# Moving 120 columns of z into the router's low product, copying the bias rows on ScalarE, splitting x in four

## The diff under test

- The low half of x times the high part of the router's weights was a product of 136 columns; it now also takes the first 120 columns of M's high part, which lies beside the router's in memory (tile MR), so 256 columns. The z products of the low half of x then do columns 120 to 511 alone, 392 columns, for all 8 tiles and 4 chunks.
- ACT copies the 120 riding columns out of PSUM, DVE adds the bias to them; ACT copies the bias into the other 392 columns of each tile. The bias is loaded later.
- x is loaded and split in four pieces; the splitting of half 1 lies behind that of M's first banks.
- ACT and DVE split u of half 1 before they do the square of m tile 3 and the finish of tile 3.
- Several tiles share room: gt and u lie in fold, the bias rows in fold_f, the squares in x0_f.

```diff
-            sp.dma_start(x0_f[:], x_0).then_inc(x0_in, 16)
-            sp.dma_start(x1_f[:], x_1).then_inc(x1_in, 16)
+            for i, chunks in enumerate(CHUNKS):
+                sp.dma_start(x0_f[:, chunks], x_0[:, chunks]).then_inc(x0_in[i], 16)
+            for i, chunks in enumerate(CHUNKS):
+                sp.dma_start(x1_f[:, chunks], x_1[:, chunks]).then_inc(x1_in[i], 16)
...
+            sp.wait_ge(lo_done, split_no("inA 3"))
+            sp.dma_start(bias_b, ffn_b.partition_broadcast(P)).then_inc(bias_in, 16)
...
+            def z_ride_out(half):
+                act.wait_ge(lo_done, split_no("inA 3"))
+                act.wait_ge(hl_summed, half + 1)
+                act.activation(z_bias[:, half * HT:(half + 1) * HT, 0:RIDE],
+                               ps[:, HL_BANK[half]:HL_BANK[half] + HT, 2 * HL:2 * HL + RIDE],
+                               ACT.Copy).then_inc(z_ride_done, 1)
+
+            def bias_rows(half):
+                act.wait_ge(bias_in, 16)
+                act.activation(z_bias[:, half * HT:(half + 1) * HT, RIDE:O],
+                               bias_b[:, RIDE:O].unsqueeze(1).broadcast_to([P, HT, O - RIDE]),
+                               ACT.Copy).then_inc(rows_done, 1)
...
-            split_hi(x0[:, HI], x0_f[:], x0_in)
-            split_hi(x1[:, HI], x1_f[:], x1_in)
-            for bank in range(FOLD_BANKS):
+            split_hi(x0[:, HI, CHUNKS[0]], x0_f[:, CHUNKS[0]], x0_in[0])
+            split_hi(x0[:, HI, CHUNKS[1]], x0_f[:, CHUNKS[1]], x0_in[1])
+            split_hi(x1[:, HI, CHUNKS[0]], x1_f[:, CHUNKS[0]], x1_in[0])
+            for bank in range(HT):
+                M_high(bank)
+            split_hi(x1[:, HI, CHUNKS[1]], x1_f[:, CHUNKS[1]], x1_in[1])
+            for bank in range(HT, FOLD_BANKS):
                 M_high(bank)
...
             hl_high_low(0)
+            z_ride_out(0)
             exp_margin(0)
             hl_high_low(1)
+            z_ride_out(1)
             exp_margin(1)
+            bias_rows(0)
             gated_high(0)
+            bias_rows(1)
...
+            u_high(1)
             square_m(3)
-            u_high(1)
...
+            def add_ride_bias(half):
+                tiles = slice(half * HT, (half + 1) * HT)
+                dve.wait_ge(bias_in, 16)
+                dve.wait_ge(z_ride_done, half + 1)
+                dve.tensor_tensor(z_bias[:, tiles, 0:RIDE], z_bias[:, tiles, 0:RIDE],
+                                  bias_b[:, 0:RIDE].unsqueeze(1).broadcast_to([P, HT, RIDE]),
+                                  ALU.add).then_inc(z_bias_done, 1)
...
-            split_lo("x0", x0[:, LO], x0_f[:], x0[:, HI])
-            split_lo("x1", x1[:, LO], x1_f[:], x1[:, HI])
-            for bank in range(FOLD_BANKS):
+            split_lo("x0 first", x0[:, LO, CHUNKS[0]], x0_f[:, CHUNKS[0]], x0[:, HI, CHUNKS[0]])
+            split_lo("x0 last", x0[:, LO, CHUNKS[1]], x0_f[:, CHUNKS[1]], x0[:, HI, CHUNKS[1]])
+            for bank in range(HT):
+                M_low(bank)
+            split_lo("x1 first", x1[:, LO, CHUNKS[0]], x1_f[:, CHUNKS[0]], x1[:, HI, CHUNKS[0]])
+            M_low(HT)
+            split_lo("x1 last", x1[:, LO, CHUNKS[1]], x1_f[:, CHUNKS[1]], x1[:, HI, CHUNKS[1]])
+            for bank in range(HT + 1, FOLD_BANKS):
                 M_low(bank)
...
+            add_ride_bias(0)
             gated_low(0)
+            add_ride_bias(1)
...
+            u_low(1)
             finish(3)
-            u_low(1)
...
-                        pe.matmul(ps[:, bank, 0:2 * HL].rearrange("p (s c) -> p s c", s=2),
-                                  x_part(half, HI, k, cols), route[:, k, :, :],
+                        pe.matmul(ps[:, bank, 0:2 * HL], x_part(half, HI, k, cols), MR[:, k, 0:2 * HL],
                                   start=(k == 0), stop=False, skip_group_check=True)
-                        mm = pe.matmul(ps[:, bank, 0:HL], x_part(half, LO, k, cols), route[:, k, HI, :],
+                        mm = pe.matmul(ps[:, bank, HL:2 * HL + RIDE], x_part(half, LO, k, cols),
+                                       MR[:, k, HL:2 * HL + RIDE],
                                        start=False, stop=(k == KC - 1), skip_group_check=True)
...
-                return pe.matmul(ps[:, Z_BANKS[t % 3], :], lhs, M[:, k, j, 0:O],
-                                 start=(k == 0 and (i, j) == PRODUCTS[0]), stop=(k == KC and (i, j) == PRODUCTS[-1]))
+                cols = slice(RIDE, O) if k < KC and (i, j) == (LO, HI) else slice(0, O)
+                return pe.matmul(ps[:, Z_BANKS[t % 3], cols], lhs, M_part(k, j, cols),
+                                 start=(k == 0 and (i, j) == PRODUCTS[0]), stop=(k == KC and (i, j) == PRODUCTS[-1]),
+                                 skip_group_check=True)
```

More of the change, by code:

```diff
@@ L38, in lora_ffn_kernel @@
     R = ER // E
+    RIDE = 120
     LANG_AT, P_AT = KC * HL, KC * HL + NT
@@ L45, in lora_ffn_kernel @@
     HI, LO = 0, 1
+    CHUNKS = (slice(0, KC // 2), slice(KC // 2, KC))
     PRODUCTS = ((HI, HI), (HI, LO), (LO, HI))
@@ L70, in lora_ffn_kernel @@
     SPLITS = ["out0_inB 0", "out 0", "inA 0", "out0_inB 1", "out 1", "inA 1", "out0_inB 2", "out 2", "inA 2",
-              "out0_inB 3", "out 3", "inA 3", "route", "x0", "x1", "B"]
+              "out0_inB 3", "out 3", "inA 3", "route", "x0 first", "x0 last",
+              "x1 first", "x1 last", "B"]
     LAST_COLS = (slice(0, O // 2), slice(O // 2, O))
@@ L90, in lora_ffn_kernel @@
         x_out = sb("x_out", [P, NT, D], F32)
-        bias_b = sb("bias_b", [P, O], F32)
         fold = sb("fold", [P, KC, 2, 2 * W], F32R)
-        route = sb("route", [P, KC, 2, HL], F32R)
         x0 = sb("x0", [P, 2, KC, HALF], F32R)
@@ L99, in lora_ffn_kernel @@
         pB = sb("pB", [P, 2, O], F32R)
-        M = sb("M", [P, FC, 2, W], F32R)
-        gt = sb("gt", [P, 2, 2, HALF], F32R)
+        MR = sb("MR", [P, FC, 2 * HL + 2 * W], F32R)
+        gt = fold[:, 0].rearrange("p s c -> p (s c)")[:, 0:4 * HALF].rearrange("p (h s c) -> p h s c", h=2, s=2)
+        u = fold[:, 1].rearrange("p s c -> p (s c)")[:, 0:4 * HALF].rearrange("p (h s c) -> p h s c", h=2, s=2)
         blocks = sb("blocks", [P, 2, Q, HT, BLK], F32)
@@ L105, in lora_ffn_kernel @@
         gt_f = sb("gt_f", [P, 2, Q, HT, BLK], F32)
-        u = sb("u", [P, 2, 2, HALF], F32R)
         experts = sb("experts", [P, E], F32)
@@ L125, in lora_ffn_kernel @@
         gated = sb("gated", [P, HT, ER], F32)
+        fold_room = fold_f[:].rearrange("p k c -> p (k c)")
+        z_bias = fold_room[:, 0:NT * O].rearrange("p (t o) -> p t o", t=NT)
+        bias_b = fold_room[:, NT * O:(NT + 1) * O]
         z_b = sb("z_b", [P, 3, O], F32)
-        square = fold_f[:, 0:2, 0:O]
+        square = x0_f[:, 0:2]
         norm2 = sb("norm2", [P, NT, 2], F32)
@@ L142, in lora_ffn_kernel @@
         route_landed = sem("route_landed")
-        x0_in = sem("x0_in")
-        x1_in = sem("x1_in")
+        x0_in = [sem(f"x0_in{i}") for i in range(2)]
+        x1_in = [sem(f"x1_in{i}") for i in range(2)]
         xt_in = [sem(f"xt_in{h}") for h in range(2)]
@@ L159, in lora_ffn_kernel @@
         hl_summed = sem("hl_summed")
+        z_ride_done = sem("z_ride_done")
+        z_bias_done = sem("z_bias_done")
+        rows_done = sem("rows_done")
         gate_step = sem("gate_step")
@@ L197, in by_block, with M_part @@
             return tokens.rearrange("p (t i c) -> p i t c", t=HT, c=BLK)
+        ROUTE_LO, ROUTE_HI = MR[:, 0:KC, 0:HL], MR[:, 0:KC, HL:2 * HL]
+        def M_part(b, part, cols):
+            at = 2 * HL + part * W
+            return MR[:, b, at + cols.start:at + cols.stop]
         @block.sync
@@ L211, in _ @@
             sp.dma_start(route_f[:], route_in).then_inc(route_landed, 16)
-            sp.dma_start(x0_f[:], x_0).then_inc(x0_in, 16)
-            sp.dma_start(x1_f[:], x_1).then_inc(x1_in, 16)
+            for i, chunks in enumerate(CHUNKS):
+                sp.dma_start(x0_f[:, chunks], x_0[:, chunks]).then_inc(x0_in[i], 16)
+            for i, chunks in enumerate(CHUNKS):
+                sp.dma_start(x1_f[:, chunks], x_1[:, chunks]).then_inc(x1_in[i], 16)
             sp.dma_start(B_f[:], ffn_B).then_inc(B_in, 16)
-            sp.dma_start(bias_b[:], ffn_b.partition_broadcast(P)).then_inc(bias_in, 16)
             x_rows = x_tok.rearrange("(t p) d -> p t d", p=P)
@@ L258, in hl_high_low @@
                     act.wait_ge(hl_summed, 1)
-                act.activation(hl_part[:], ps[:, HL_BANK[half]:HL_BANK[half] + HT, HL:2 * HL],
+                act.activation(hl_part[:], ps[:, HL_BANK[half]:HL_BANK[half] + HT, 0:HL],
                                ACT.Copy).then_inc(hl_part_done, 1)
+            def z_ride_out(half):
[9 more added lines that the diff above has]
+                               ACT.Copy).then_inc(rows_done, 1)
             def exp_margin(half):
@@ L270, in M_high @@
                     cols, at = (COLS_A, 0) if bank < FC else (COLS_B, b_at(b))
```

(44 more changed lines are left out.)

## What the kernel has to compute

```python
# layer 1: base product plus a LoRA over the two best experts
logits = x @ Wr.T + bias_of_language          # 8 columns
h      = x @ A                                # 128 columns
gates  = softmax over the two largest logits
x1     = x @ W.T + 2.0 * (h * gates) @ B
# layer 2
z = x1 @ V + b
u = x1 @ C                                    # 128 columns
m = (u * p) @ G
gamma = min(0.5 * norm(z) / (norm(m) + 1e-6), 1)
out = x + z + gamma * m
```

## Where the time went without the edit

| what | before |
|---|---|
| median of 3 runs | 77.32 us |
| the profiled execution's own time | 77.52 us |
| its span | 75.7 us |
| PE busy | 69.2 us (91%) |
| DVE busy | 45.0 us (59%) |
| ACT busy | 33.1 us (44%) |
| POOL busy | 11.1 us (15%) |
| mean granted TensorE clock | 0.979 |
| one fold product of 256 columns (L505), own record | 292 ns |
| ACT conversion of half of x, 2048 columns (L253) | 1.92 us |
| ACT busy from 33 to 36 us, and from 36 to 40 us | 0.20 us, 0.63 us |
| ACT turns gated h of half 0 into its high part (L276) | starts at 38.09 us |

### Its profile

How to read it: one execution, slowest core, us unless ns; L and a number is a source line. 1 busy time by engine, 2 the same in 40 slices (tenths; PEclk the granted TensorE clock), 3 DMA queues, 4 the chain that set the end, 5 groups by cost and what they waited for, 6 DMA issues and landing times.

```text
span 75.7 us, 1051 instructions
## 1 busy us (share of the span) xinstructions
PE 69.2 (91%) x366; PEld 59.0 (78%) x366; DVE 45.0 (59%) x123; ACT 33.1 (44%) x75; POOL 11.1 (15%) x13
## 2 busy tenths in 40 slices
PE   5989999999999999999999999999999999999200
PEld 2359999999989999888888888888888688888000
DVE  0057239917999968998830663154691936339860
ACT  6356239586999031301030266735608151290400
POOL 1000000000000000000000297005106051240630
PEclk9999999999999999999999999999999999999965
DMA  0899999999991000030432200003033040302504
GB/s 11 275 301 347 372 430 435 413 291 344 384 375 58 3 0 0 4 120 34 131 138 66 72 0 0 0 0 138 0 143 138 0 147 0 138 0 77 200 0 139
DMA packets 5669, 10.85 MB, mean 143 GB/s; under 512 B 544, under 2 KB 2336, under 8 KB 5408
## 3 DMA queue, kind: packets, MB, share of 16 engines
q1 hardware_dynamic: 5664, 10.78, 39.6%
HBM read 8.16 MB, written 2.62 MB: 142 GB/s over the span
## 4 chain that ended last, share of the span: by engine, by line
PE 56%; DMA 16%; SPq 6%; issue 6%; DVE 5%; ACT 3%; POOLq 2%; POOL 2%; DVEq 1%
PE ps L557 32%; DMA x_f<-x 16%; PE ps L578 9%; PE ps L547 8%; PE ps L605 5%; DVE x L349 3%; PE ps L550 3%; ACT x L253 3%; POOLq L77 2%; POOL x_out L247 2%; SPq L210 1%; SPq L208 1%; SPq L207 1%; SPq L206 1%; DVE z_b L428 1%
## 5 line engine op out<-in xcount | busy, mean ns | idle before, releaser
L557 PE MATMUL ps<-M,x 128*128 128x512 f32 x96 | 23.0, 390 | 0.0
L557 PEld LDWEIGHTS ps<-M,x 128*128 128x128 f32 x96 | 17.9, 188 | 3.7
L247 POOL TENSOR_TENSOR x_out<-x_out,z_b 128x512 f32<-128x512 f32 x8 | 10.8, 1358 | 60.8 <-DVE z_b L428 60.8
L349 DVE TENSOR_TENSOR fold<-fold_f,fold 128x384 fp32r<-128x384 f32 (+1 forms) x12 | 6.7, 599 | 7.8 <-ACT fold L253 7.8
L497 PE MATMUL ps<-fold 128*128 128x384 f32 x60 | 10.9, 334 | 0.0
L286 ACT ACTIVATE fold_f<-z_b 128x512 f32<-128x512 f32 x7 | 4.4, 631 | 13.7 <-DVE z_b L428 13.6
L497 PEld LDWEIGHTS ps<-fold 128*128 128x128 f32 x60 | 10.3, 188 | 0.0
L505 PE MATMUL ps<-fold 128*128 128x256 f32 x60 | 8.6, 292 | 0.3 <-ACT fold L253 0.3
L505 PEld LDWEIGHTS ps<-fold 128*128 128x128 f32 x60 | 7.8, 192 | 1.2 <-ACT fold L253 0.9
L253 ACT ACTIVATE fold<-fold_f 128x384 fp32r<-128x384 f32 (+1 forms) x12 | 6.2, 554 | 5.5 <-DMA fold_f<-w_fold 5.3
L547 PE MATMUL ps<-route,x 128*128 128x272 f32 x32 | 7.7, 336 | 0.1
(11 more groups left out here) (52 smaller groups left out, 64.3 us busy)
## 6 DMA issues: line engine op xcount, KB each, us to landing
x_f<-x SPq DMA_DIRECT2D x2, 1024.0 KB, 11.2
x_out<-x_tok SPq DMA_DIRECT2D x2, 1024.0 KB, 15.4
out<-x_out SPq DMA_DIRECT2D x7, 256.0 KB, 2.0
fold_f<-w_fold SPq DMA_DIRECT2D x2, 640.0 KB, 7.6
fold_f<-w_fold SPq DMA_DIRECT2D x4, 192.0 KB, 3.4
fold_f<-w_fold SPq DMA_DIRECT2D x2, 256.0 KB, 3.7
blocks_dram<-blocks SPq DMA_DIRECT2D x2, 256.0 KB, 2.1
gt_f<-blocks_dram SPq DMA_DIRECT2D x8, 64.0 KB, 1.9
```

Of the source, the lines that this page charges most:

```text
L247: pool.tensor_tensor(x_out[:, t, :], x_out[:, t, :], z_b[:, t % 3, :], ALU.add).then_inc(xz_done, 1)
L349: dve.tensor_tensor(lo, raw, hi.bitcast(F32), ALU.subtract).then_inc(lo_done, 1)
L557: return pe.matmul(ps[:, Z_BANKS[t % 3], :], lhs, M[:, k, j, 0:O], start=(k == 0 and (i, j) == PRODUCTS[0]), stop=(k == KC and (i, j) == P ...
```

## On the chip

Change in run time: -1.4%.

| what | before | after |
|---|---|---|
| median | 77.30 us (4 runs, 77.19 to 77.45) | 76.03 us (4 runs, 75.85 to 76.40) |
| ratio, after to before | | 0.9858, 95% interval 0.9820 to 0.9895 |
| the profiled execution's own time, span | 77.52 us, 75.7 us | 76.40 us, 74.6 us |
| PE busy | 69.2 us | 68.5 us |
| DVE busy | 45.0 us | 46.6 us |

Faster, but by 1.1 to 1.3 us where 1.7 were forecast. The median lies inside the forecast range; the ratio puts the time at 0.9858 x 77.32 = 76.22 us, just above its upper edge.

The account below looks back on a forecast made before the run. PE was taken to bound the kernel from about 20 us; -1.4 (cut z) + 0.3 (router pairs) - 0.3 (splitting x) - 0.3 (u first) = -1.7 us, so 75.6 us, 75.2 to 76.2 eight times in ten.

Parts of the forecast that it names:

- PE bounds the kernel from 20 us on: From about 20 us PE issues products back to back until the last z; the tail of some 5.7 us stays unchanged.
- 32 cut products save 0.05 us each, 1.6 us: z products on PE: cut from 512 to 392 columns at about 0.43 ns a column, 32 cuts remove 1.6 us.
- The last tile's 0.2 us come to nothing: Last z tile: its cuts gain nothing, since DVE, finishing tile 6, begins the last bias addition after PE's product ends.
- The router's pairs get 0.3 us dearer in all: Router on PE: a pair goes from 0.236 to 0.245 us, adding 0.3 us over 32 pairs.
- the rival that the short product cost only the 0.065 us: Router: 120 more columns cost 1.7 us, eating z's saving; with bias copies delaying z, 77.8 us; slower in all 0.04.
- Splitting x saves 0.3 us: Ahead of the router: it could start at 22.50 us instead of 22.81, behind M's first low part; saves 0.3 us.
- Taking u of half 1 first saves 0.3 us: Around m of tile 4: six products take 1.68 us instead of 1.37; the new order takes away these 0.3 us.
- The bias copies fit into ACT's idle time: ACT: copies of some 1.5 us each fall where it is nearly idle, 33 to 38 and 39 to 42 us.
- the rival to the forecast: Bias copies hold up gated h's high part and z by about a microsecond; with dearer router, 77.8 us; slower 0.04.

## Review

### Why the prediction was right in its direction and a third to a half too large

**The main cause.** The change is faster because 32 z products were made 120 columns shorter: with these 120 columns put back into z, and all else of the change kept, PE needs 39.70 us instead of 37.94 from the first z product to the last m tile (called the stretch below), 1.76 us more. It is less fast than forecast above all because the products of 512 columns, whose length nothing in the change touches, now follow each other after 231 to 232 ns on the mean instead of 226.7. The new place of M is enough to do this: M was moved into one tile with the router's weights, where its blocks no longer begin at the same place modulo 512 bytes as x. Moving M by 64 bytes in the kernel before (and the tiles behind it by 128), with the computation as it was, brought the uneven pace there too, 39.62 / 171 = 231.7 ns a product over the stretch, and 1.0045 times the time (1.0010 to 1.0081). In the changed kernel about half of the shortfall of the stretch goes away when M is put back at x's place; the other half stays, and its cause is not shown.

**PE bounds the kernel from 20 us on.** Right from the router to the z of tile 6: of the stretch's saving of 39.21 - 37.94 = 1.27 us, 1.18 us had been reached at the bias addition of tile 6 (34.65 to 33.47 us after the first z product). Behind it the tail is a chain through other engines.

**32 cut products save 0.05 us each, 1.6 us.** Right for the cut products themselves, by the 1.76 us above. The step that failed is the silent part of the term, that the other products would keep the pace of the kernel before. There, the 0.229 us a product used in the forecast was a mean over products that were still settling to 226.7 ns. With the changed layout and no cut products at all, the 171 products of the stretch take 39.70 us, 232 ns each; before, they took 39.21 less a stall of 0.29, so 227.6 ns each. That is 0.78 us given back: in this form, without the shorter products, the changed kernel timed 77.13 us beside 77.25, no faster than before (1.0019, 0.9976 to 1.0061). In the changed kernel the stretch was to lose 1.9 us (1.6 and the 0.3 at m of tile 4) and lost 1.27, so 0.6 us are missing.

**The layout is not all of it.** With M padded to x's place modulo 512 bytes (and 128 columns moved instead of 120), u of half 1 ran at 226.7 ns again and the stretch took 37.52 us, against 37.84 without the padding. The forecast's arithmetic for it would be 39.21 - 0.29 - 32 x 0.054 = 37.2 us (0.054 us for 128 columns at 0.42 ns). So about half of the shortfall there, 0.32 of 0.65 us, belongs to the place, by one trace of each. The other half comes where cut products lie between the full ones: there the z products stay uneven even at x's place. That the mix of lengths is its cause was not shown, since the mix was not tried in the old layout, nor the padded layout without it.

**The last tile's 0.2 us come to nothing.** Right. From the bias addition of tile 6 to that of tile 7 it is 4.95 us before and after, and also in the kernels without the shorter products and with the padding: a chain through DVE and ACT, not PE.

**The router's pairs get 0.3 us dearer in all.** Right: 0.25 us (7.60 to 7.85 us for 32 pairs). That also disposes of the rival that the short product cost only the 0.065 us shown for it in the chain of waits, which would have added 1.7 us. The chain's cut between the two products of a pair was not to be taken at its word, only their sum.

**Splitting x saves 0.3 us.** It did between the two traces compared, 0.31 us ahead of the router. But a second execution of the kernel before, and the one with M moved by 64 bytes, start the router 1.79 and 1.78 us after the fold's last group without any wait, as the changed kernel does, with x in two pieces. So this term was read from one execution and is not a gain in each: a second step that was taken for more than it is. Where the wait is absent the change gives back the router's 0.25 us without anything in return. How often it occurs in the timed runs is not known, and the splitting was not undone by itself.

**Taking u of half 1 first saves 0.3 us.** Right by the traces: the six products around m of tile 4 take 1.39 us instead of 1.68, and 1.70 in the second execution of the kernel before. This order was not undone by itself either.

**The bias copies fit into ACT's idle time.** Right. They take 1.50 us each, at 34.16 and 39.45 us, in the trace after the change:

```profile
34.16 1.50 ACT L292 ACTIVATE fold_f<-fold_f 128x1568 f32<-128x1568 f32 x1
38.91 0.63 ACT L310 ACTIVATE fold<-gt_f 128x512 fp32r<-128x512 f32 x1 [3.26 <-DMA gt_f<-blocks_dram]
39.45 1.50 ACT L292 ACTIVATE fold_f<-fold_f 128x1568 f32<-128x1568 f32 x1
```

In between ACT waits 3.26 us for gated h to come back from memory, so the copy did not hold it up, as the rival to the forecast had it; gated h comes 0.8 us later than before (38.91 instead of 38.09), and its low part is ready at 40.27, 0.67 us before PE takes it at 40.94.

### What to carry to other kernels

When a change moves tiles or packs them together, look at the pace of the products that it does not touch: a busy PE without a single wait can still be 2% slower, and over 170 products that is most of a microsecond. In this case it helped to let operands of one stream of products begin at the same place modulo 512 bytes; in another kernel it is worth a try where room allows. Read the pace from start to start once it has settled, not as the mean of a stage. Where a gain is 1 to 2% and start-up varies by half a microsecond or more, compare a stretch of the trace between two events on the same engine, and before a short wait is counted as a gain, look whether it is there in a second execution.

### What the runs showed of the hardware that was not expected

- **A settled and an unsettled pace of TensorE.** With x, M, gt, u and pB all at the same place modulo 512 bytes, products of 512 columns settle after 5 to 10 products at 226.7 ns, in both traces of the kernel before; a stall unsettles them for about ten. In three other layouts (eight traces) they never settle for long, and u of half 1 runs at 231 to 233 ns. In a fourth, padded to the same place modulo 512 bytes, it is at 226.7 ns. What in the chip does this, and whether 512 is the exact period, stays open: places equal modulo 256 but not 512 were not tried.
- **The uneven pattern repeats.** In the changed layout u of half 1 shows the same intervals within 2 ns in kernels with 128, 112 and no riding columns (228, 230, 232, 232, 229, 237, 232, 233, 236 ns in the one with 128).
- **The granted clock does not show it.** It is at 2.4 GHz through the z stretch before and after. The Trainium skill (TensorE: Matmul & The Clock Gate, section Back-to-back issue gap) gives for an isolated product at this clock N / 2.4 + 2.5 ns, an estimate of 216 ns for 512 columns. This case's float32 products, each with its weight load, take 226.7 ns at best and 231 ns on the mean in the unsettled state; here the measurement decides.
- **Short products have a floor.** A pair of 272 and 136 columns takes 0.237 us (7.60 / 32), one of 272 and 256 columns 0.245 us (7.85 / 32): 120 columns for 8 ns, where 120 columns of a 512-column product are worth some 50.
